# Cross attention of layer 0: the order of TensorE's turn, with the query projection after the second scores and the key projection in the last quarter

## The chip, the cores and the metric

The kernel is one program that runs on the 8 NeuronCores of one Trainium2 chip. The metric is device time in microseconds (us) of the slowest core. The 8 cores sit on two dies of four. Before the change, three runs gave 1305.91 us as their median (1305.85 to 1312.84).

## The reference, cut to what matters

The reference is a decoder of two layers on x of shape (32, 64, 512) with a context of the same shape. Each layer is attention, cross attention and a feed-forward part, each added to its input and normalised. The change lies in the cross attention of layer 0, whose "channels" are the 64 positions of a sequence and whose "time" is the 512 features:

```python
q = Wq @ x + bq;  k = Wk @ cond + bk;  v = Wv @ cond + bv      # 64x64 weights, per sequence
k, v = pad(k, 8 left, 7 right), pad(v, 8 left, 7 right)
dots[b,h,t,w] = sum_d q[b,h,d,t] * k[b,h,d,t+w] * 8**-0.5      # 8 heads of 8 channels, window 16
out[b,h,d,t]  = sum_w softmax(dots)[b,h,t,w] * v[b,h,d,t+w]
x = layernorm(x + Wo @ out + bo)
```

## The kernel before, in words

The rows are cut into 16 tiles of 128 rows, two sequences each (`NT = 16`). Layer 0's two attentions (`attentions0`, from line 603) go through all 16 tiles on every core. First come the turns of the self attention, then those of the cross attention, about 294 to 611 us of the span. A sliding window of 16 is computed as dense blocks: 16 queries by 32 keys (`SPAN`), 32 such blocks per tile, with a band of masks added first.

The cross attention is software-pipelined over turns t (`cross.TURNS`), and each engine has its own hand-written order of work. In turn t the tensor engine, TensorE (PE), works for five tiles at once (from line 1020): scores of tile t+1, output projection of tile t-2, query and key projection of tile t+2, value projection and the transposes of probabilities and values of tile t, and the weighted sum ("attend") of tile t-1.

Two kinds of matmul follow each other there:

- **short ones**: the scores (line 934; a half of a tile, `g` = 0 or 1, is 64 products of 32x64 by 32, which the trace shows as 128 matmuls) and attend (line 964; `phase` 0 or 1, `half` 0 or 1, each quarter 64 matmuls of 32x32 by 64);
- **wide ones**: the four projections, each two matmuls of 128x128 by 512 in the trace (query 899, key 904, value 908, output 973), the two band matmuls ahead of each half of scores (928), and the 128x128 transposes of the probabilities (945), of the values (916) and of pieces of the feed-forward weights (355 and 358).

The order of a turn is: scores g=0, output projection, query projection, scores g=1, key projection, attend (0,0), value projection, attend (0,1), transposed probabilities, transposed values, attend (1,0), attend (1,1), and in turns with a weight piece its transposes. `SECOND_TURNS = (1, 3, ..., 13)` prepare a weight piece, and its transposes come two turns later, so the odd turns 3 to 15 have weight transposes ("weight turns") and the even ones have none ("plain turns").

The other engines follow with orders of their own. VectorE (DVE): maximum and difference of scores g=0 (1299, 1303), residual and moments of tile t-2 (1328, 137 to 141), the same for scores g=1, the weight piece (306 to 317 in odd turns, 401 and 332 to 334 in even ones), three head sums of attend phase 0 (1322, `own_heads`), the softmax sum and its reciprocal (1308, 1313), two extrema (1333, 1334), and the three head sums of phase 1. ScalarE (ACT): exponentials of g=0 (1145), `keep_q` (1118, four masked copies of the query bank), exponentials of g=1, `keep_k` (1126), `keep_v` (1132), `first_heads` phase 0 (1161), two copies of transposed probabilities (1153), a normalisation (170), two copies of transposed values (1139), `first_heads` phase 1, copies of the weight banks. GpSimd (POOL) multiplies the probabilities by the reciprocal (1446).

The projections, the value transposes ("va", "vb") and the weight pieces share two PSUM banks of `ps_w` in turn. The list `USES` (line 498) gives the order of uses; `wait_for_bank` makes use n wait until use n-2 has been copied out. Attend (1,0) and the next quarters wait for the head sums through `o_step` (line 957). SyncE's loads wait for `v_done` and `y_ready` and for the weight buffers in use.

Of the kernel before, what the change touches and what calls it, by code (L numbers as in the profile page):

```python
# [486 lines left out]
class Cross:  # L487
# [7 lines left out]
    CR = 4  # L495
    N_CONST = 16 * 4
    TURNS = range(-1, NT + 3)
    USES = (("y", -2), ("q", 2), ("k", 2), ("v", 0), ("va", 0), ("vb", 0))

    def __init__(self, nc, s, norm, blocks, first_rows, at_weights, at_wide, at_probs, dots, pr, ps_s, ps_o, ps_w):  # L500
        W, QH, SPAN, SLOTS, NBLK = self.W, self.QH, self.SPAN, self.SLOTS, self.NBLK
# [101 lines left out]
def attentions0(nc, base, x_in, x_mid, x_out, ctx, wq, wk, wv, wo, w, k, xq, weights, block_turns, cross_block_turns, first_rows):  # L603
# [6 lines left out]
    with Scope(nc, "a0") as s:  # L610
# [23 lines left out]
        def cut(count):  # L634
# [22 lines left out]
        cross = Cross(nc, s, norm, cross_blocks, first_rows,  # L657
                      w_all[:, :, :, :].rearrange("p e c n -> p (e c n)").bitcast(F32), full[:, :, :].rearrange("p c n -> p (c n)"),
                      pT[:, :, :].rearrange("p (r c) n -> p r c n", r=4), sc_words[:, :], pr_words[:, :, :],
                      ps_s[:, :, :, :, :].rearrange("p j a e k -> p (j a e k)"), ps_r[:, :, :, :].rearrange("p b c n -> p (b c n)"),  # L660
                      ps_qkv[:, :].rearrange("p (b n) -> p b n", b=2))
# [40 lines left out]

        USES = (("o", -1), ("x", 3), ("q", 2), ("k", 2), ("y", -1))

# [29 lines left out]
        with s.block() as block:  # L734
# [64 lines left out]
            def _(pe):  # L799
# [96 lines left out]
                def project_q(turn):  # L896
                    pe.wait_ge(xt_in[(NT + turn) % XR], 16 * ((NT + turn + XR - 1) // XR))
                    cross.wait_for_bank(pe, "q", turn)
                    pe.matmul(cross.bank("q", turn), cross.wts[:, 0, :], xt[:, (NT + turn) % XR, :], start=True, stop=True).then_inc(cross.q_done, 1)  # L899

                def project_k(turn):
                    pe.wait_ge(cross.ct_in[turn % cross.CR], 16 * ((turn + cross.CR - 1) // cross.CR))
                    cross.wait_for_bank(pe, "k", turn)
                    pe.matmul(cross.bank("k", turn), cross.wts[:, 1, :], cross.ct(turn), start=True, stop=True).then_inc(cross.k_done, 1)
# [44 lines left out]
                def cross_attend(turn, phase, half):  # L949
                    if phase == 0 and half == 0:  # L950
                        pe.wait_ge(cross.pT_ready, 2 * turn)
                        pe.wait_ge(cross.vT_ready, 2 * turn)
                    done = 2 * (turn - 1) + phase
                    if done == 0 and half == 0:

                        pe.wait_ge(norm.y_ready, NT)
                    if done and half == 0:
                        pe.wait_ge(cross.o_step, 3 * done)
                    for n in range(4 * half, 4 * half + 4):
                        for r in range(4):  # L960
                            for b in range(2):
                                i = 2 * phase + b
                                part, c, u = slice(32 * i, 32 * i + 32), n // 2, n % 2
                                mm = pe.matmul(cross.ps_o[32 * r:32 * r + 32, b, n, :, :].rearrange("p h a -> p (h a)"),
                                               cross.vT[part, turn % 2, u, c, 32 * r:32 * r + 32], cross.pT(turn)[part, r, c, 64 * u:64 * u + 64],
                                               start=True, stop=True, tile_position=(32 * i, 32 * r))
                    if half == 1:
                        mm.then_inc(cross.o_done, 1)
# [51 lines left out]
                for t in cross.TURNS[2:]:  # L1020
                    if cross.real(t + 1):
                        cross_scores(t + 1, 0)
                    if cross.real(t - 2):
                        cross_output(t - 2)
                    if cross.real(t + 2):
                        project_q(t + 2)
                    if cross.real(t + 1):
                        cross_scores(t + 1, 1)
                    if cross.real(t + 2):
                        project_k(t + 2)  # L1030
                    if cross.real(t - 1):
                        cross_attend(t - 1, 0, 0)
                    if cross.real(t):
                        project_v(t)
                    if cross.real(t - 1):
                        cross_attend(t - 1, 0, 1)
                    if cross.real(t):
                        cross_turn_probs(t)
                    if cross.real(t):
                        turn_v(t)  # L1040
                    if cross.real(t - 1):
                        cross_attend(t - 1, 1, 0)
                        cross_attend(t - 1, 1, 1)
                    if cross.turned_piece(t) is not None:
                        for j in range(cross.blocks.banks(cross.turned_piece(t))):
                            use = cross.blocks.banks_until(cross.turned_piece(t)) + j
                            cross.wait_for_bank(pe, "block", use)
                            cross.blocks.turn(pe, cross.turned_piece(t), cross.bank("block", use).rearrange("p (c n) -> p c n", n=P), ident, 4 * j, 4 * j + 4)
# [5 lines left out]
            def _(act):  # L1054
# [67 lines left out]
                def keep_k(turn):  # L1122
                    act.wait_ge(cross.k_done, turn)
                    if turn > 2:
                        act.wait_ge(cross.scored, 2 * (turn - 2))
                    nc.scalar.activation(cross.kp[:, turn % 2, cross.LEFT:cross.LEFT + D], cross.bank("k", turn), ACT.Identity, bias=cross.bias[:, 1:2]).then_inc(cross.k_ready, 1)
# [7 lines left out]
                def keep_turned_v(turn):  # L1134
                    if turn > 2:
                        act.wait_ge(cross.o_done, 2 * (turn - 2))
                    for u, what in enumerate(("va", "vb")):
                        act.wait_ge(cross.v_turned, 2 * (turn - 1) + u + 1)
                        nc.scalar.copy(cross.vT[:, turn % 2, u, :, :].rearrange("p c n -> p (c n)"), cross.bank(what, turn)).then_inc(cross.vT_ready, 1)
# [16 lines left out]
                def first_heads(turn, phase):  # L1156

                    act.wait_ge(cross.o_done, 2 * (turn - 1) + phase + 1)
                    if phase == 0 and turn > 1:
                        act.wait_ge(cross.y_done, turn - 1)  # L1160
                    nc.scalar.activation(cross.own(phase), cross.found(0), ACT.Copy, scale=cross.head_mask[:, 0:1]).then_inc(cross.o_first, 1)  # L1161
# [52 lines left out]
                for t in cross.TURNS[2:]:  # L1214
                    if cross.real(t + 1):
                        cross_exps(t + 1, 0)
                    if cross.real(t + 2):
                        keep_q(t + 2)
                    if cross.real(t + 1):
                        cross_exps(t + 1, 1)  # L1220
                    if cross.real(t + 2):
                        keep_k(t + 2)
                    if cross.real(t):
                        keep_v(t)
                    if cross.real(t - 1):
                        first_heads(t - 1, 0)
                    if cross.real(t):
                        cross_keep_probs(t, 0)
                        cross_keep_probs(t, 1)
                    if t == 1:  # L1230
                        norm.normed_on_scalar(act, NT)
                    if cross.real(t - 2):
                        if t - 2 > 2:
                            act.wait_ge(cross.ends_ready, t - 4)
                        norm.normed_on_scalar(act, NT + t - 2)
                    if cross.real(t):
                        keep_turned_v(t)
                    if cross.real(t - 1):
                        first_heads(t - 1, 1)
                    if cross.turned_piece(t) is not None:  # L1240
                        n = cross.turned_piece(t)
                        for j in range(cross.blocks.banks(n)):
                            cross.blocks.keep_bank(act, n, j, cross.bank("block", cross.blocks.banks_until(n) + j).rearrange("p (c n) -> p c n", n=P))
                    if cross.turned_piece(t - 1) is not None:
                        n = cross.turned_piece(t - 1)
                        act.wait_ge(cross.blocks.whole_kept, cross.blocks.banks_until(n + 1))
                        cross.blocks.high(act, n)
# [2068 lines left out]
```

## Time and profile before

| | us |
|---|---|
| median of three runs | 1305.91 |
| the profiled execution's own time | 1303.27 |
| its span (slowest core, core 4) | 1301.4 |
| spans of the 8 cores | 1278.9 to 1301.4 |
| PE busy in the span | 1070.4 (82%) |
| DVE busy | 988.4 (76%) |
| ACT busy | 656.4 (50%) |
| POOL busy | 385.2 (30%) |

The times are of one profiled execution on core 4, unless another core is named. A row of the timeline shows the start, the duration, the engine and the line; successive matmuls overlap a little, so the distance between two starts is somewhat less than a duration. The idle time before an operation stands in brackets with what ended it; "issue" there means that the engine waited for nothing that the profile shows. The granted clock is the share of 2.4 GHz that TensorE was allowed, so 0.50 is 1.2 GHz.

### The profile page before, as it was taken

The page shows a single profiled execution, that of the slowest core. Times are in us where ns is not written, and L with a number is a line of the kernel's source. Part 1 is how long each engine was busy: PE and PEld are TensorE (multiplying, and loading weights), DVE is VectorE, ACT ScalarE, POOL GpSimd, SP SyncE. Part 2 cuts the span into 40 slices and gives each one's busy share as a digit, 9 for nine tenths or more (in the row PEclk, how much of TensorE's full clock was granted, in tenths as well). Part 3 has the DMA queues.
Part 4 walks back from the last instruction along what each step waited for, and adds up shares of the span by engine and source line. Part 5 has one row for each costly group of instructions (what it writes and reads, how often), then busy time and mean ns, then how long its engine had stood idle before and what let it go on. Part 6 is the DMA issues. An engine that isn't in the chain of part 4 may idle for free. (4 is left out here: it accounts for less than half of the span.)

```text
span 1301.4 us, 34331 instructions; the slowest of 8 cores (1278.9 to 1301.4 us)
## 1 busy us (share of the span) xinstructions
PE 1070.4 (82%) x14970; PEld 677.2 (52%) x14970; DVE 988.4 (76%) x1464; ACT 656.4 (50%) x964; POOL 385.2 (30%) x301
## 2 busy tenths in 40 slices
PE   5799999978999899995699999995628998946577
PEld 3466666546666666663344444443414765613464
DVE  3898888865788887875776469989982698979764
ACT  2455555574656565653122269978941644423221
POOL 1355444552134324333000022223630011214410
PEclk9798888897988998876699999997757998978579
DMA  5111110131122121101210022262437467411100
GB/s 150 50 50 50 50 50 30 38 99 35 48 67 74 58 66 51 37 16 39 65 41 17 1 89 96 98 182 80 165 69 208 139 200 206 154 27 53 53 11 17
DMA packets 55441, 98.50 MB, mean 76 GB/s; under 512 B 14492, under 2 KB 17660, under 8 KB 53916
## 3 DMA queue, kind: packets, MB, share of 16 engines
q1 hardware_dynamic: 55292, 96.31, 24.5%
q8 instruction: 118, 1.93, 0.6%
q14 instruction: 31, 0.25, 0.1%
HBM read 75.58 MB, written 20.71 MB: 74 GB/s over the span
## 5 line engine op out<-in xcount | busy, mean ns | idle before, releaser
L1825 PE MATMUL f0g_ps_w<-f0x_xqT,f0u_wgu 128*128 128x512 f16 (+1 forms) x1056 | 233.7, 382 | 6.0 <-ACT f0g_up L1887 4.6
L1825 PEld LDWEIGHTS f0g_ps_w<-f0x_xqT,f0u_wgu 128*128 128x128 f16 (+1 forms) x1056 | 105.7, 101 | 129.4 <-ACT f0g_up L1887 7.6
L1446 POOL TENSOR_TENSOR a_pr<-a_pr,a_cross_rs 128x1024 f32<-128x1024 f32 x32 | 60.5, 1910 | 149.0 <-DVE a_cross_rs L1313 149.0
L2104 POOL TENSOR_SCALAR f_inner<-f0g_gate_count,f0g_gate_par 128x512 f32<-128x512 uint16 (+1 forms) x44 | 33.7, 767 | 216.9 <-ACT f0g_gate_count L1877 216.9
L934 PEld LDWEIGHTS a_ps_s<-a_kp,a_full 32*64 32x64 f32 x4096 | 74.9, 151 | 24.1 <-issue 24.1
L1145 ACT ACTIVATE a_pr<-a_sc 128x1024 f32<-128x1024 f32 x32 | 33.9, 1058 | 106.1 <-DVE a_sc L1303 106.0
L934 PE MATMUL a_ps_s<-a_kp,a_full 32*64 32x32 f32 x4096 | 79.5, 233 | 7.2 <-issue 7.2
L819 PE MATMUL a_ps_qkv<-a_w_all,f0w_wd 128*128 128x256 f16 (+1 forms) x384 | 75.9, 363 | 7.2 <-DVE f0w_wd L57 7.2
L1299 DVE TENSOR_REDUCE a_cross_mx<-a_ps_s 128x32 f32<-128x1024 f32 x32 | 39.1, 1222 | 45.5 <-PE a_ps_s L934 45.5
L1866 ACT ACTIVATE f_inner<-f0g_ps_w 128x512 f32<-128x512 f32 (+1 forms) x44 | 26.3, 597 | 91.2 <-PE f0g_ps_w L1825 91.2
L1990 DVE TENSOR_REDUCE f0g_gate_ends<-f_inner 128x1 f32<-128x512 f32 (+1 forms) x44 | 30.1, 683 | 46.4 <-ACT f_inner L1866 46.2
L819 PEld LDWEIGHTS a_ps_qkv<-a_w_all,f0w_wd 128*128 128x128 f16 x384 | 41.3, 108 | 35.2 <-issue 15.2
L1439 POOL TENSOR_TENSOR a_pr<-a_pr,a_rs 128x2048 f32<-128x2048 f32 x16 | 57.9, 3621 | 3.8 <-DVE a_rs L1287 3.8
L1322 DVE SCALAR_TENSOR_TENSOR a_w_all<-a_ps_r,a_head_mask,a_w_all 128x256 f32<-128x256 f32 x96 | 46.3, 482 | 13.5 <-ACT a_w_all L1161 11.0
L892 PE MATMUL a_ps_r<-a_w_all,f0w_wd 128*128 128x512 f16 x192 | 49.5, 413 | 6.6 <-ACT f0w_wd L1065 6.6
L1099 ACT ACTIVATE a_pr<-a_sc 128x2048 f32<-128x2048 f32 x16 | 30.6, 1914 | 38.5 <-DVE a_sc L1278 38.4
L157 POOL TENSOR_TENSOR a_rstd<-a_ve,keep_m_half 128x1 f32<-128x1 f32 x32 | 17.6, 550 | 107.7 <-DVE a_ve L141 107.7
L2594 PE MATMUL m_ps_yo<-h_out_weights,m_aT 128*128 128x512 f16 x192 | 42.8, 379 | 3.5 <-DVE m_aT L57 3.3
L1118 ACT ACTIVATE a_full<-a_ps_qkv,a_q_bias,a_head_mask 128x512 f32<-128x512 f32 x64 | 44.4, 773 | 2.1 <-PE a_ps_qkv L899 1.5
L2543 PE MATMUL m_ps_w<-m_xT,m_wq 128*128 128x256 f16 x384 | 44.4, 273 | 0.0
L1274 DVE TENSOR_REDUCE a_mx<-a_ps_s 128x32 f32<-128x2048 f32 x16 | 36.6, 2289 | 9.2 <-PE a_ps_s L856 9.2
L1428 POOL TENSOR_TENSOR f0w_wd<-f0w_wd 128x512 f32<-128x512 f32 x16 | 20.3, 1268 | 74.0 <-DVE f0w_wd L1267 74.0
(337 smaller groups left out, 2704.4 us busy)
## 6 DMA issues: line engine op xcount, KB each, us to landing
up_scratch<-f0g_up SPq DMA_DIRECT2D x40, 256.0 KB, 2.8
f0x_xqT<-up_scratch SPq DMA_DIRECT2D x10, 1024.0 KB, 4.8
x_after<-a_xn SPq DMA_DIRECT2D x32, 256.0 KB, 2.3
h_stage<-in_latent_q SPq DMA_DIRECT2D x8, 1024.0 KB, 9.6
h_stage<-in_latent_o SPq DMA_DIRECT2D x8, 1024.0 KB, 9.0
a_xt<-in_x SPq DMA_DIRECT2D x16, 256.0 KB, 3.6
a_xt<-x_after SPq DMA_DIRECT2D x16, 256.0 KB, 2.8
f0u_xg<-x_after SPq DMA_DIRECT2D x16, 256.0 KB, 2.6
```

The lines of the kernel that those rows point to most:

```text
L819: mm = pe.matmul(ps_qkv[:, lo:hi], xT[:, m, c, :], w_all[:, n, c, lo:hi], start=(c, m, n) == products[0], stop=(c, m, n) == products[-1])
L892: mm = pe.matmul(bank("y", turn).rearrange("p c n -> p (c n)"), oT[:, m, c, :], w_all[:, n, c, NW:], start=(c, m, n) == products[0], stop= ...
L934: mm = pe.matmul(cross.ps_s[64 * u:64 * u + 64, r, n, :], cross.q[part, turn % 2, 2 * n + u, :, :].rearrange("p h a -> p (h a)"), cross.kp ...
L1118: ins = nc.scalar.activation(cross.q[:, turn % 2, :, h, :], cross.bank("q", turn).rearrange("p (n a) -> p n a", a=cross.W), ACT.Identity, ...
L1274: nc.vector.tensor_reduce(mx[:, :], scores, AX.X, ALU.max).then_inc(mx_ready, 1)
L1299: nc.vector.tensor_reduce(cross.per_row(cross.mx, g), cross.pair(cross.ps_s, g), AX.X, ALU.max).then_inc(cross.mx_ready, 1)
L1322: nc.vector.scalar_tensor_tensor(cross.own(phase), cross.found(h), cross.head_mask[:, h:h + 1], cross.own(phase), ALU.mult, ALU.add).then_ ...
L1439: nc.gpsimd.tensor_tensor(part, part, rs[:, :].unsqueeze(2).broadcast_to([P, NH, S]), ALU.mult).then_inc(probs_ready, 1)
L1446: nc.gpsimd.tensor_tensor(part, part, cross.per_row(cross.rs, g).unsqueeze(2).broadcast_to([P, 2 * cross.SLOTS, cross.SPAN]), ALU.mult).th ...
L1825: mm = pe.matmul(ps_w[0:r, bank, :], wgu[:, a, m, c, it * P:it * P + r], xqT[:, g, b, c, :], start=(c, a, b) == products[0], stop=(c, a, b ...
L2543: mm = pe.matmul(b[:, r * STEP:(r + 1) * STEP], pieces.wq[:, g % 2, m, c, h * HD1:(h + 1) * HD1], xT[:, n, c, :], start=(c, m, n) == produ ...
L2594: mm = pe.matmul(ps_y[:, t, :], aT[:, m, r, 2 * t:2 * t + 2, :].rearrange("p b q -> p (b q)"), pieces.wo[:, g % 2, n, r, :], start=g == 0 ...
```

## The change

On TensorE the query projection of tile t+2 goes from between the output projection and scores g=1 to behind scores g=1, the place of the key projection. The key projection of tile t+2 goes behind attend (1,0), so that it stands between the two quarters of phase 1. The turn is then: scores, output, scores, query, attend, value, attend, transposes of probabilities and values, attend, key, attend, and the weight transposes if there are any. The list of bank uses is changed to match. On ScalarE `keep_k` moves behind the copies of the transposed values, ahead of `first_heads` phase 1, and `first_heads` phase 0 moves ahead of `keep_v`. Nothing is added or removed.

```diff
@@ class Cross
-    USES = (("y", -2), ("q", 2), ("k", 2), ("v", 0), ("va", 0), ("vb", 0))
+    USES = (("y", -2), ("q", 2), ("v", 0), ("va", 0), ("vb", 0), ("k", 2))
@@ block.tensor
                         cross_output(t - 2)
-                    if cross.real(t + 2):
-                        project_q(t + 2)
                     if cross.real(t + 1):
                         cross_scores(t + 1, 1)
                     if cross.real(t + 2):
-                        project_k(t + 2)
+                        project_q(t + 2)
                     if cross.real(t - 1):
                         cross_attend(t - 1, 0, 0)
...
                     if cross.real(t - 1):
                         cross_attend(t - 1, 1, 0)
+                    if cross.real(t + 2):
+                        project_k(t + 2)
+                    if cross.real(t - 1):
                         cross_attend(t - 1, 1, 1)
@@ block.scalar
                         cross_exps(t + 1, 1)
-                    if cross.real(t + 2):
-                        keep_k(t + 2)
+                    if cross.real(t - 1):
+                        first_heads(t - 1, 0)
                     if cross.real(t):
                         keep_v(t)
-                    if cross.real(t - 1):
-                        first_heads(t - 1, 0)
...
                         keep_turned_v(t)
+                    if cross.real(t + 2):
+                        keep_k(t + 2)
                     if cross.real(t - 1):
                         first_heads(t - 1, 1)
```

## Rows read from the trace of the kernel before

**Rows 1.** The page: granted clock of TensorE in 40 equal slices of the span, in tenths.

```profile
PEclk9798888897988998876699999997757998978579
```

**Rows 2.** Windows: length, busy us (x instructions) of PE, PEld, DVE, ACT, POOL; then clock, DMA share, GB/s.

```profile
342.37:569.62 227.25, 208.68 (x6635) 148.40 (x6634) 188.88 (x258) 137.94 (x207) 79.73 (x62) 0.91 0.18 56
436.05:455.05 19.00, 17.01 (x553) 12.50 (x548) 16.41 (x21) 11.10 (x16) 7.08 (x6) 0.90 0.27 83
455.05:474.42 19.37, 17.81 (x562) 12.62 (x560) 15.41 (x22) 11.94 (x19) 6.24 (x5) 0.92 0.14 45
```

**Rows 3.** Windows: end of a weight turn; end of the next, plain turn; what follows it.

```profile
430.80:436.00 5.20, 4.13 (x188) 3.34 (x170) 3.61 (x7) 2.35 (x6) 3.96 (x3) 1.00 0.15 54
...
447.90:451.30 3.40, 2.50 (x154) 1.83 (x157) 3.37 (x4) 2.16 (x5) 0.67 (x1) 1.00 0.27 91
451.40:458.10 6.70, 6.28 (x116) 4.35 (x109) 4.54 (x7) 0.72 (x2) 5.48 (x3) 0.50 0.01 2
```

**Rows 4.** Timeline of PE: start us, us; first half of a turn at full clock.

```profile
436.05 1.13 PE L973 MATMUL a_ps_qkv<-a_w_all,a_wts 128*128 128x512 f32 x2
437.02 1.02 PE L899 MATMUL a_ps_qkv<-a_xt,a_wts 128*128 128x512 f32 x2
...
440.40 1.12 PE L904 MATMUL a_ps_qkv<-a_more_ct,a_wts 128*128 128x512 f32 x2
441.45 0.85 PE L964 MATMUL a_ps_r<-a_w_all 32*32 32x64 f32 x64
442.47 1.12 PE L908 MATMUL a_ps_qkv<-f0u_xg,a_wts 128*128 128x512 f32 x2 [0.17 <-ACT a_full L1118]
```

**Rows 5.** Timeline of PE: the end of that plain turn and the start of the next.

```profile
447.83 1.00 PE L964 MATMUL a_ps_r<-a_w_all 32*32 32x64 f32 x77 [0.50 <-DVE a_w_all L1322]
449.73 0.74 PE L964 MATMUL a_ps_r<-a_w_all 32*32 32x64 f32 x51 [0.91 <-issue]
450.41 0.60 PE L928 MATMUL a_ps_s<-a_band,a_ident 128*128 128x512 bf16 x2
...
453.41 1.71 PE L934 MATMUL a_ps_s<-a_kp,a_full 32*64 32x32 f32 x54 [0.42 <-issue]
455.05 2.08 PE L973 MATMUL a_ps_qkv<-a_w_all,a_wts 128*128 128x512 f32 x2
456.92 1.63 PE L899 MATMUL a_ps_qkv<-a_xt,a_wts 128*128 128x512 f32 x2
```

**Rows 6.** Timeline of PE: idle stretches at the ends of two other plain turns.

```profile
413.19 1.07 PE L934 MATMUL a_ps_s<-a_kp,a_full 32*64 32x32 f32 x49 [1.12 <-issue]
...
489.36 0.46 PE L964 MATMUL a_ps_r<-a_w_all 32*32 32x64 f32 x15 [1.82 <-issue]
```

**Rows 7.** Timeline of PE: weight transposes at the end of a weight turn.

```profile
470.17 1.14 PE L358 MATMUL a_ps_qkv<-keep_ident,a_rnd 128*128 128x128 f32 x8
471.51 0.55 PE L358 MATMUL a_ps_qkv<-keep_ident,a_rnd 128*128 128x128 f32 x3 [0.20 <-ACT a_whole L416]
```

**Rows 8.** Timeline of DVE: plain turn (first three rows), weight turn (last).

```profile
436.17 1.23 DVE L1299 TENSOR_REDUCE a_cross_mx<-a_ps_s 128x32 f32<-128x1024 f32 x1 [1.66 <-PE a_ps_s L934]
...
446.25 1.52 DVE L1322 SCALAR_TENSOR_TENSOR a_w_all<-a_ps_r,a_head_mask,a_w_all 128x256 f32<-128x256 f32 x3
...
451.60 1.51 DVE L1322 SCALAR_TENSOR_TENSOR a_w_all<-a_ps_r,a_head_mask,a_w_all 128x256 f32<-128x256 f32 x3
...
466.44 1.52 DVE L1322 SCALAR_TENSOR_TENSOR a_w_all<-a_ps_r,a_head_mask,a_w_all 128x256 f32<-128x256 f32 x3 [0.69 <-ACT a_w_all L1161]
```

**Rows 9.** Timeline of ACT in the plain turn of rows 4 and 5.

```profile
439.65 2.77 ACT L1118 ACTIVATE a_full<-a_ps_qkv,a_q_bias,a_head_mask 128x512 f32<-128x512 f32 x4
443.05 1.06 ACT L1145 ACTIVATE a_pr<-a_sc 128x1024 f32<-128x1024 f32 x1 [0.63 <-DVE a_sc L1303]
444.01 0.67 ACT L1126 ACTIVATE a_kp<-a_ps_qkv,a_bias 128x512 f32<-128x512 f32 x1
...
448.20 1.07 ACT L1139 COPY a_w_all<-a_ps_qkv 128x512 f32<-128x512 f32 x2
```

## The prediction

> **What bounds the kernel now.** I read the views in this order: the page, windows over the stage, the windows at the ends of two turns, then the timelines of TensorE, VectorE and ScalarE in one turn. The page's row of the granted clock is below 10 in most slices of the stage (slices 9 to 18), although TensorE hardly stands still there [rows 1]. The twelve turns 3 to 14, from the output projection at 342.37 us to the one at 569.62, last 227.25 us, of which TensorE is busy 208.68 and VectorE 188.88, at a clock of 0.91 [rows 2]. So TensorE is the bound, with VectorE close behind it. One pair of turns (a weight and a plain one) lasts 227.25 / 6 = 37.88 us.
>
> The loss has a place. At the end of the weight turn the clock stays at 1.00; at the end of the plain turn it is 1.00 until about 451.3 and then 0.50 for 6.7 us [rows 3]. That repeats: each of the six plain turns 4 to 14 ends in such a drop, no weight turn does. What TensorE does before the drop is short matmuls: 128 of attend from 447.83, the band, then the scores, until the output projection at 455.05, with idle stretches of 0.91 and 0.42 us between [rows 5]. The weight turn has the same run, but 11 wide transposes stand in it for 1.9 us (470.17 to 472.06) [rows 7]. So I read the drop as the answer to a long run of short matmuls and idle time with nothing wide inside. While the clock is low, the output projection takes 2.08 us instead of 1.13, and 54 score matmuls 1.71 us, which makes 4.05 for 128, against 2.05 at full clock [rows 4, 5].
>
> **The change, part by part.** I count from the start of the output projection (time 0 of a turn, 436.05 in rows 4) at full clock.
>
> *The query projection* now follows scores g=1. The key projection stood at 440.40; without the query's 0.9 us ahead of it, that place comes at 439.5, so the query starts at 3.45 and ends at 4.55 instead of 2.0 [rows 4]. Scores g=1 come 0.9 us earlier, but VectorE is busy until then anyway at full clock: nothing gained. The value projection no longer waits for `keep_q` (0.17 us, at most a few tenths a turn) [rows 4], but the transposed values now wait for `keep_v`, which lies behind it: nothing either.
>
> *ScalarE's chain.* `keep_q` began at 3.60 (439.65) and can now begin at 4.7. From there to the copies of the transposed values took 448.20 - 439.65 = 8.55 us; of that the wait of 0.63 goes, since VectorE's difference is now ready first, and so does `keep_k` (0.6), which moves behind: 7.3 [rows 9]. The first of the two copies takes 0.55. In the new list the key's bank is that of "va", two uses before, so the key can't start before 4.7 + 7.3 + 0.55 = 12.55, say 12.6. The head sums of phase 0 release attend (1,0) at 447.77 (11.7), which ends at about 12.5 [rows 5, 8]. In the plain turn the two meet; in the weight turn VectorE's share is shorter and TensorE will stand for about 1 us ahead of the key. Behind the key on TensorE's queue are attend (1,1), the weight transposes and the next scores, and VectorE waits for those.
>
> *The plain turn* is then 12.6 + key 1.05 + attend (1,1) 0.8 + band and scores 2.5 = 16.95 us [rows 4, 5]. VectorE works without a wait from 436.17 to 453.11, which is 16.95, and 0.1 for the hand-over makes 17.05 [rows 8]; this is the larger. The idle stretch at the end of the plain turn was 0.91 + 0.42 here, 1.12 and 1.82 in two others, 1.42 on average of the three [rows 5, 6]. It can vanish, since the key gives 1.05 us in which nothing short is consumed, or stay whole: between 0 and 1.42, and I take 0.5, since the key covers most of it. The plain turn: 17.55.
>
> *The weight turn* has the same 16.95 and the transposes' 1.9: 18.85 [rows 7]. The pair is 36.4 without any drop, 1.48 less than now. Turns 1 to 14 project queries and keys, seven pairs: -10.4 us.
>
> *The drops.* The run from key to output projection is attend 0.8, band and scores 2.5 and the idle 0.5, 3.8 us where it was 7.2 (447.83 to 455.05). It is shorter, not gone, so I expect drops in 3 pairs of 7. What one costs has two bounds. If the output projection and the band behind it bring the clock back: 0.95 and 0.45, which delay the query and thereby the whole chain by 1.4 us [rows 4, 5]. If not, scores g=1 (+2.0) and the query (+0.95) run low too: 4.4 us. Now the output and query projections stand together, 3.8 us wide at low clock, and end the drop; the change parts them, so the long form is real. I take 2.4, nearer to the short, since now the clock returns within the two projections [rows 3]. 3 x 2.4 = 7.2, so the sum is -10.4 + 7.2 = -3.2 us.
>
> *Transposes.* In the trace they hold the clock: the weight turn's end is at 1.00 [rows 3, 7]. The Trainium skill, TensorE: Matmul & The Clock Gate, Part 4: PE-mode transpose, says that transposes do not count as work for the clock in the way matmuls do. By that the ends of weight turns are as exposed as the others, and they would see 3 more drops, another 7.2 us (+4.0 in all, 1309.9 on the scale of the median). The trace speaks against it here, and I go by the trace.
>
> *What costs nothing.* `first_heads` phase 0 ahead of `keep_v` swaps two operations of about the size of `keep_k` (0.67) [rows 9] on an engine with slack there; VectorE is still on the weight piece. If that cover were gone, it would cost some 0.6 a turn. `keep_k` (0.67) runs beside attend (1,1) (0.8); behind it waits `first_heads` phase 1, which needs attend (1,1) anyway. If it came later, scores g=0 would wait for it, a tenth or two. SyncE's loads follow `v_done` and `y_ready`, which come no later; POOL's order is unchanged.
>
> The profiled execution took 1303.27 us, 2.64 less than the median. -3.2 gives 1300.1 on its scale and **1302.7** on that of the median.
>
> **The rivals.**
> 1. *The drops vanish.* For it: the run is halved. Against: 3.8 us of short work and idle time stay together. -10.4 us: 1295.5.
> 2. *Slower: the drops stay.* Mechanism: what fells the clock is the idle stretch at the end of the plain turn, which all six have [rows 5, 6] and which stays at 1.42, together with a recovery that the parted projections make longer. Price: 7 x 0.92 for the idle time, 7 x 2.4 for drops, less 10.4: +12.8, so 1318.7; with the long form in every pair +26.8, 1332.7. It decides from about 4 drops of 7 at that idle time. Against it: the idle time needs to survive the key's 1.05 us. The Trainium skill, TensorE: Matmul & The Clock Gate, HAM oscillation, puts oscillation down to idle gaps of TensorE; by that rule spreading wide work among the short does nothing by itself, and this rival's time would follow. The weight turns speak against it in part: their ends have idle time too (PE is busy 4.13 of the 5.20 us up to 436.00) and keep 1.00 [rows 3].
> 3. *ScalarE's chain doesn't bind and the drops vanish.* Then the weight turn's key follows attend (1,0) at once, 1.1 us earlier: -10.4 - 7.7, so 1287.8. Against: the copy that frees the bank came at 448.20 already in the old order [rows 9].
> 4. *No net change.* The key's time in the last quarter gives back exactly what the clock returns: 1305.9.
>
> **How the numbers follow.** Forecast (some drops left) 0.42, own range 1297 to 1310; rival 1 0.20; rival 2 0.22; rival 3 0.10; rival 4 0.06. One per cent is 13 us, about what a measurement of this kernel can tell from no change. Faster than 1292.8: all of rival 3 and half of rival 1 (an idle time of 0 instead of 0.5 takes off another 3.5 us), 0.20. Slower than 1319.0: 0.17 of rival 2 and a little of the forecast, 0.18. Between: 0.62. The range 1290 to 1320 leaves out most of rival 3 and the upper half of rival 2, about 0.2.
>
> **What would show it.** In the trace after: the key (line 904) stands between two runs of 64 attend matmuls and starts about 12.6 us after the output projection, later in weight turns than attend (1,0) ends, released by ACT a_w_all line 1139; `keep_q` starts at about 4.7. Full-clock pairs last about 36.4 us. The clock falls in about three plain turns, near the end of scores g=0, and each drop is either short or reaches to the transposed probabilities. I am wrong if the key never waits for ScalarE, if the clock falls in places other than the end of the plain turn (ahead of the key, say, where TensorE will now stand idle), or if the number of drops is still six or seven.

## The result, and the profile after

The changed kernel took 1320.31 us (median of 19 runs), the kernel before 1313.71 us beside it (median of 19). In some runs of either kernel the cores of a die are slower at a lower clock; the medians hold these runs and the ratio leaves them out. The ratio is **1.0088, 95% interval 1.0052 to 1.0124**: slower by 0.9%, some 11.6 us. Forecast was -3.2 us.

The granted clock over the page's 40 slices after, which answers [rows 1]:

```profile
PEclk9888888988687997998599999997767999977689
```

The eleventh slice (328 to 361 us), in which the stage's second turn runs, is at 6 where it was at 9. Windows of the changed kernel on its slowest core, core 5 (columns as in [rows 2]): from the first band matmul to the output projection of turn 3, which I call the opening, and turns 3 to 14:

```profile
296.40:352.00 55.60, 49.68 (x1302) 33.69 (x1302) 32.21 (x36) 22.78 (x31) 14.02 (x9) 0.75 0.09 29
352.02:587.80 235.78, 216.25 (x6634) 150.75 (x6633) 188.99 (x258) 140.16 (x207) 77.20 (x60) 0.89 0.17 54
```

The opening of the kernel before, on core 4:

```profile
293.70:342.37 48.67, 42.34 (x1302) 31.40 (x1302) 32.31 (x36) 22.53 (x31) 12.39 (x9) 0.86 0.11 33
```

And turns 3 to 14 of the changed kernel on core 2, which had hardly any low clock:

```profile
348.10:566.60 218.50, 198.62 (x6635) 138.67 (x6634) 188.28 (x258) 138.98 (x207) 77.78 (x61) 0.98 0.18 58
```

So the same code needs 218.5 us on one core and 235.8 on another, and the clock (0.98 and 0.89) goes with it. The table has the means of such windows over all eight cores, for each kernel. Low time is the time at half the clock, that is length x (1 - clock) x 2. A drop is one unbroken stretch of it that begins in turns 3 to 14. "Clean" turns have none of it.

| kernel, means over 8 cores | opening us | turns 3-14 us | low time there us | drops there per core | of these over 13 us | clean plain / weight turn us |
|---|---|---|---|---|---|---|
| before | 48.4 | 228.2 | 46.5 | 6.5 | 0.75 | 17.25 (4 turns) / none |
| after | 54.3 | 229.2 | 33.1 | 2.75 | 1.4 | 17.63 / 18.45 |
| e3_opening | 51.0 | 230.7 | 35.4 | 3.25 | 1.6 | 17.55 / 18.44 |
| e1_key_only | 51.8 | 227.8 | 30.6 | 5.9 | 0.6 | 17.39 / 18.23 |
| e8_key_from_turn_3 | 47.7 | 227.9 | 29.5 | 6.1 | 0.6 | 17.33 / 18.27 |
| e6_key_only_turned_first | 50.2 | 225.7 | 37.7 | 6.0 | 0.5 | 17.24 / 17.73 |
| e2_query_only | 49.3 | 233.4 | 51.4 | 6.5 | 1.6 | 17.41 / 18.05 (1 turn) |
| e4_wide_behind_output | 55.7 | 231.0 | 26.5 | 3.5 | 0.75 | 18.02 / 18.72 |
| e5_wide_before_scores | 50.5 | 218.7 | 19.3 | 3.1 | 0.25 | 17.49 / 17.52 |
| e7_band_ahead | 47.9 | 223.8 | 34.9 | 5.0 | 1.25 | 17.58 / 17.60 |
| e10_twice_again | 49.9 | 217.2 | 17.0 | 3.25 | 0 | 17.41 / 17.49 |
| e9_ahead_and_twice | 50.1 | 217.2 | 13.1 | 2.6 | 0.25 | 17.53 / 17.86 |
| e11_twice_after_plain | 49.4 | 221.0 | 25.9 | 4.0 | 0.1 | 17.52 / 17.47 |

One execution of each kernel stands behind a row, and cores of one kernel differ by several us, so a difference of 1 us or 2 in the longer column decides nothing. The rest of the stage (turn 15 to its end) took 39.0 us before and 37.9 after. The whole stage: before 311.6 to 318.8 us (mean 315.5), after 309.5 to 330.5 (mean 321.4). The mean is 5.9 us longer, the slowest core of the eight 11.7, about the measured loss; how far that agreement carries is said under the third point below.

The opening in the timeline of TensorE, changed kernel, core 5:

```profile
308.14 2.07 PE L934 MATMUL a_ps_s<-a_kp,a_full 32*64 32x32 f32 x128
310.14 0.61 PE L928 MATMUL a_ps_s<-a_band,a_ident 128*128 128x512 bf16 x2
310.67 0.66 PE L934 MATMUL a_ps_s<-a_kp,a_full 32*64 32x32 f32 x30
311.50 1.70 PE L934 MATMUL a_ps_s<-a_kp,a_full 32*64 32x32 f32 x98 [0.16 <-issue]
313.12 1.79 PE L899 MATMUL a_ps_qkv<-a_xt,a_wts 128*128 128x512 f32 x2
...
320.22 1.09 PE L916 MATMUL a_ps_qkv<-keep_ident,a_full 128*128 128x128 f32 x8 [0.94 <-ACT a_full L1133]
323.31 1.68 PE L904 MATMUL a_ps_qkv<-a_more_ct,a_wts 128*128 128x512 f32 x2 [2.00 <-ACT a_w_all L1140]
325.81 1.01 PE L928 MATMUL a_ps_s<-a_band,a_ident 128*128 128x512 bf16 x2 [0.82 <-issue]
```

Turn 1 has neither an output projection nor an attend. Without the query between them, the two halves of the scores follow each other with only the band between. The key waits 2.00 us for ScalarE's copy (line 1140), and the next scores stand still for another 0.82: in the program they wait for `keep_k`, and nothing is left to put between. The band of these next scores takes 1.01 us at low clock instead of 0.59. In this execution every core had a drop of 17 or 20.5 us that began between 308 and 325 us. Low time in the opening was 12.9 us before and 26.3 after, as means of the cores. Within either kernel the opening gets longer by 0.32 to 0.34 us with each us of low time, so by an estimate from these rows 4.4 of the 5.9 us that the opening lost are the clock's; the rest is not split further.

A clean stretch of the changed kernel on core 2, TensorE at the end of a weight turn, and ScalarE beside it:

```profile
396.31 0.85 PE L964 MATMUL a_ps_r<-a_pT,a_w_all 32*32 32x64 f32 x64
398.31 1.10 PE L904 MATMUL a_ps_qkv<-a_more_ct,a_wts 128*128 128x512 f32 x2 [1.14 <-ACT a_w_all L1140]
399.34 0.85 PE L964 MATMUL a_ps_r<-a_pT,a_w_all 32*32 32x64 f32 x64
400.12 1.09 PE L355 MATMUL a_ps_qkv<-keep_ident,a_rnd 128*128 128x128 f32 x8
...
403.80 1.13 PE L973 MATMUL a_ps_qkv<-a_w_all,a_wts 128*128 128x512 f32 x2
```

```profile
397.54 1.11 ACT L1140 COPY a_w_all<-a_ps_qkv 128x512 f32<-128x512 f32 x2
399.44 0.69 ACT L1127 ACTIVATE a_kp<-a_ps_qkv,a_bias 128x512 f32<-128x512 f32 x1 [0.79 <-PE a_ps_qkv L904]
```

The key stands 1.14 us still until the first of the two copies of the transposed values is done, as forecast (about 1 us). Over all clean turns of the eight cores it stands still for 1.03 us in weight turns and for 0.40 in plain ones. The following plain turn runs from 403.80 to 420.89, 17.1 us.

A drop, on core 5: the windows ahead of it and of it, then TensorE inside:

```profile
502.30:508.10 5.80, 5.14 (x242) 3.50 (x242) 5.13 (x7) 3.55 (x7) 3.04 (x2) 0.99 0.16 58
508.10:525.10 17.00, 16.54 (x297) 11.01 (x298) 11.14 (x16) 6.85 (x9) 4.01 (x4) 0.50 0.09 34
```

```profile
505.70 1.83 PE L934 MATMUL a_ps_s<-a_kp,a_full 32*64 32x32 f32 x110
508.56 0.84 PE L934 MATMUL a_ps_s<-a_kp,a_full 32*64 32x32 f32 x18 [1.04 <-issue]
509.34 2.08 PE L973 MATMUL a_ps_qkv<-a_w_all,a_wts 128*128 128x512 f32 x2
511.21 1.06 PE L928 MATMUL a_ps_s<-a_band,a_ident 128*128 128x512 bf16 x2
512.20 3.64 PE L934 MATMUL a_ps_s<-a_kp,a_full 32*64 32x32 f32 x128
515.77 2.08 PE L899 MATMUL a_ps_qkv<-a_xt,a_wts 128*128 128x512 f32 x2
517.77 1.18 PE L964 MATMUL a_ps_r<-a_pT,a_w_all 32*32 32x64 f32 x64
518.88 2.08 PE L908 MATMUL a_ps_qkv<-a_more_ct,a_wts 128*128 128x512 f32 x2
...
521.99 3.45 PE L945 MATMUL a_ps_s<-keep_ident,a_pr 128*128 128x128 f32 x16
```

It begins at the end of scores g=0. The output projection and the band don't end it, and from there on TensorE works at half the clock until the transposed probabilities. The kernel before had most drops over with output and query projection, or soon after [rows 3, 5]: 46 of its 52 lasted 10.2 us or less.

### The profile page after: what moved, and what is told of

It reads as the page before. It is cut to its first block and busy times, and to the rows that moved or that the text cites. A ratio compares the mean times of both kernels' runs of the same rounds, so it can differ in the third digit from the quotient of the medians.

```text
span 1311.6 us, 34331 instructions; the slowest of 8 cores (1288.6 to 1311.6 us)
## 1 busy us (share of the span) xinstructions
PE 1087.6 (83%) x14970; PEld 682.9 (52%) x14970; DVE 988.5 (75%) x1464; ACT 659.2 (50%) x964; POOL 384.5 (29%) x301
## 5 line engine op out<-in xcount | busy, mean ns | idle before, releaser
L1867 ACT ACTIVATE f_inner<-f0g_ps_w 128x512 f32<-128x512 f32 (+1 forms) x44 | 26.3, 597 | 90.3 <-PE f0g_ps_w L1826 90.3
L1100 ACT ACTIVATE a_pr<-a_sc 128x2048 f32<-128x2048 f32 x16 | 30.6, 1913 | 38.5 <-DVE a_sc L1279 38.4
L2544 PEld LDWEIGHTS m_ps_w<-m_xT,m_wq 128*128 128x128 f16 x384 | 39.0, 102 | 5.9 <-issue 0.6
```

The lines of the kernel that those rows point to most:

```text
L2544: mm = pe.matmul(b[:, r * STEP:(r + 1) * STEP], pieces.wq[:, g % 2, m, c, h * HD1:(h + 1) * HD1], xT[:, n, c, :], start=(c, m, n) == produ ...
```

## The experiments

Theory A: the loss comes from the query's move (the opening, and drops that are not ended early). Theory B: it comes from the key's wait for ScalarE. On what fells the clock: theory C, the run of short matmuls; theory D, the idle stretch in it. The ratios are to the kernel before, run on the same chip.

**e1_key_only.** Against the changed kernel:

```diff
                     if cross.real(t - 2):
                         cross_output(t - 2)
+                    if cross.real(t + 2):
+                        project_q(t + 2)
                     if cross.real(t + 1):
                         cross_scores(t + 1, 1)
-                    if cross.real(t + 2):
-                        project_q(t + 2)
```

> Only the key projection moves to the last quarter (with its ScalarE copy and the list of bank uses); the query projection stays between the output projection and scores g=1. Theory A (the loss comes from the query's move: both halves of the scores side by side in turns 1 and 2, and output and query parted, so that a drop of the clock is not ended early): the opening of the stage, from the first band matmul to the output projection of turn 3, is back at about 48.4 us (mean of the cores before; 54.3 in the changed kernel), drops last 6.8 us or less instead of 17, and the time is 5 to 12 us under the kernel before (ratio 0.991 to 0.996). Theory B (the loss comes from the key's wait for ScalarE's copies in the last quarter): the wait stays, and the time is 4 to 12 us above before (1.003 to 1.009).

Measured: 1.0016 (0.9995 to 1.0037), between the two. Of 5.9 drops a core 0.6 are long, as theory A says. The run on core 3, ahead of, in and behind such a drop:

```profile
368.30:372.30 4.00, 3.32 (x131) 2.54 (x132) 2.29 (x5) 1.41 (x2) 4.00 (x3) 1.00 0.01 4
372.40:375.70 3.30, 3.30 (x6) 0.89 (x4) 3.23 (x4) 1.28 (x2) 0.95 (x1) 0.50 0.02 5
375.80:379.00 3.20, 3.20 (x194) 2.95 (x194) 1.37 (x3) 2.35 (x4) 0.81 (x2) 1.00 0.58 169
```

The clock falls within the output projection, and the query right behind it brings it back in 3.4 us. But the opening is 51.8 us, not 48.4, and the gain that A promised is missing: the key costs something too. Low time is 30.6 us, hardly less than the 33.1 of the changed kernel, since the key also left a gap where it had stood. Core 4, TensorE ahead of and in such a place, then the windows ahead of the drop and in it:

```profile
523.22 2.07 PE L934 MATMUL a_ps_s<-a_kp,a_full 32*64 32x32 f32 x128
525.21 0.32 PE L964 MATMUL a_ps_r<-a_pT,a_w_all 32*32 32x64 f32 x10
526.30 0.77 PE L964 MATMUL a_ps_r<-a_pT,a_w_all 32*32 32x64 f32 x54 [0.77 <-issue]
527.00 1.65 PE L908 MATMUL a_ps_qkv<-f0u_xg,a_wts 128*128 128x512 f32 x2
```

```profile
520.90:527.40 6.50, 5.73 (x203) 3.86 (x200) 6.11 (x8) 3.73 (x5) 2.81 (x3) 1.00 0.26 83
527.50:530.90 3.40, 3.40 (x72) 2.14 (x71) 3.03 (x7) 2.11 (x3) 0.00 (x0) 0.50 0.01 2
```

Scores g=1 and attend (0,0) now follow each other with nothing wide between. Of this kernel's 47 drops 26 begin in the middle of a turn, 5 to 10 us after the output projection, in weight turns as in plain ones; it is the same in e8 and e6 (28 of 49, 29 of 48), which also leave that place empty. Before it was 1 of 52, and none of 22 in the changed kernel, where the query stands there.

**e2_query_only.** Against the kernel before:

```diff
-                    if cross.real(t + 2):
-                        project_q(t + 2)
                     if cross.real(t + 1):
                         cross_scores(t + 1, 1)
+                    if cross.real(t + 2):
+                        project_q(t + 2)
                     if cross.real(t + 2):
                         project_k(t + 2)
```

> Only the query projection moves behind scores g=1, with the key projection right behind it; bank uses and ScalarE's order as before the change. Theory A: the opening costs 6 us more than before, the run of short matmuls in the last quarter is whole again, so that there are as many drops as before (one a pair) and most are long: 12 to 35 us above before (ratio 1.009 to 1.027). Theory B: at most 3 us above before (1.002), since the key no longer waits for ScalarE.

Measured: 1.0126 (1.0092 to 1.0159), the slowest of all. As many drops as before, 6.5 a core, of which 1.6 over 13 us and 1.5 more of 10 us. The opening costs 0.9 us instead of the expected 6: in it the query's place alone does little.

**e3_opening.** Against the changed kernel:

```diff
+                    if cross.real(t + 2) and not cross.real(t - 2):
+                        project_q(t + 2)
                     if cross.real(t + 1):
                         cross_scores(t + 1, 1)
-                    if cross.real(t + 2):
+                    if cross.real(t + 2) and cross.real(t - 2):
                         project_q(t + 2)
```

> The changed kernel, with the query projection back between the two halves of the scores in turns 1 and 2 alone, which have no output projection. Theory A: the drop of 17 to 20 us at about 322 us of the span goes, the opening is back at 48 to 49 us, and the time is 5 to 6 us under the changed kernel, about 1.003 to 1.005 of before. Theory B: as the changed kernel, 1.007 to 1.010 of before.

Measured: 1.0029 (0.9998 to 1.0060); the changed kernel with its 1.0088 did not run beside it. The opening went from 54.3 to 51.0 us, short of the expected 48 to 49, its low time from 26.3 to 18.0, and turns 3 to 14 stayed as they were (230.7). So the query's place in turns 1 and 2 is worth 3.3 us in the presence of the moved key.

**e8_key_from_turn_3.** Against e1_key_only (the list of bank uses and ScalarE's `keep_k` follow):

```diff
+    FIRST_USES = (("y", -2), ("q", 2), ("k", 2), ("v", 0), ("va", 0), ("vb", 0))
...
+                    if cross.real(t + 2) and t <= 2:
+                        project_k(t + 2)
                     if cross.real(t - 1):
                         cross_attend(t - 1, 0, 0)
...
-                    if cross.real(t + 2):
+                    if cross.real(t + 2) and t > 2:
                         project_k(t + 2)
```

> e1_key_only with turns 1 and 2 in the old order. If the key's share of the longer opening is its place in turns 1 and 2 (there the next scores wait for its copy with no attend between), the opening is back at 48 to 49 us from 51.8, and the time is 3 us under e1_key_only: ratio 0.998 to 1.000. If the opening was longer for the clock's sake alone (the drops at 282 to 322 us), it stays at 51 to 52 us.

Measured: 0.9985 (0.9933 to 1.0037). The opening is 47.7 us, as before, with 11.1 us of low time where e1_key_only has 20.4: the key in the last quarter of turns 1 and 2 made it 4.1 us longer. With 3.3 for the query that is 7.4, somewhat more than the 5.9 seen; the two overlap.

**e6_key_only_turned_first.** Against e1_key_only:

```diff
+                    if cross.real(t):
+                        keep_turned_v(t)
                     if t == 1:
                         norm.normed_on_scalar(act, NT)
...
-                    if cross.real(t):
-                        keep_turned_v(t)
                     if cross.real(t + 2):
                         keep_k(t + 2)
```

> The key projection alone in the last quarter, as in e1_key_only, and ScalarE's two copies of the transposed values moved ahead of the normalisation (0.7 us), which frees the key's bank that much earlier. If the wait for that copy holds up TensorE in most turns, turns 3 to 14 get 0.5 us a turn shorter at equal low time, 4 to 6 us together (ratio 0.996 to 0.999 of before). If the wait is hidden under something else (VectorE's head sums), the time stays that of e1_key_only, 1.000 to 1.003.

Measured: 0.9999 (0.9953 to 1.0045), which does not separate the two expectations. The clean turns do: the weight turn goes from 18.23 to 17.73 us, the plain one from 17.39 to 17.24. The key's own wait in clean weight turns goes from 0.78 to 0.11 us. So the wait for the copy holds up weight turns by about 0.5 us. What was gained went at the end of the stage, which took 42.3 us against 38.8. The normalisation comes later there, and low time is 21.8 us against 17.0; which of the two costs the time is not shown.

**e4_wide_behind_output** is the changed kernel with the edit of e5 below, for g=1 instead of g=0.

> The changed kernel with the two band matmuls ahead of scores g=1 issued twice (the mask is added twice, which leaves the softmax as it is): 0.5 us more wide work a turn right behind the output projection. Theory A: drops in turns 3 to 14 last 3.4 to 6.8 us instead of 13.7 to 20.5, and what the extra work costs (at most 0.5 us in 16 turns, 8 us, part of it under VectorE) is about given back: 1.003 to 1.010 of before, with the twelve turns 3 to 14 at 222 us or less on every core. Theory B: drops as in the changed kernel and 0.5 us a turn more: 1.012 to 1.016.

Measured: 1.0055 (1.0016 to 1.0094). Long drops became rarer (0.75 a core instead of 1.4 to 1.6, one execution each) but were not gone, and the 222 us on every core were missed (221.6 to 239.2). Clean turns grew by 0.4 and 0.3 us. So half a microsecond behind the output projection seems to help a drop to end, and does not make sure of it.

**e5_wide_before_scores.** Against the kernel before:

```diff
-                    for r in (2 * g, 2 * g + 1):
-                        pe.matmul(cross.ps_s[:, r, :, :], ident16[:, :], ...,
-                                  start=True, stop=False)
+                    for again in range(2 if g == 0 else 1):
+                        for r in (2 * g, 2 * g + 1):
+                            pe.matmul(cross.ps_s[:, r, :, :], ident16[:, :], ...,
+                                      start=again == 0, stop=False)
```

> The kernel before, with the two band matmuls ahead of scores g=0 issued twice (the mask is added twice, the softmax stays as it is): 0.5 us more wide work a turn in the long run of short matmuls, the idle stretches left alone. Theory C (a run of short matmuls without wide ones fells the clock): time at the low clock in turns 3 to 14 falls from 46 us (mean of the cores before) to 25 or less, and at 0.39 us lost per us of low clock that gives back 8 us, against at most 6 us of extra work: ratio 0.996 to 1.001. Theory D (the idle stretch at the end of the plain turn fells it): low time stays at 40 to 50 us, ratio 1.003 to 1.006.

Measured: 0.9943 (0.9888 to 0.9999). Low time fell from 46.5 to 19.3 us. This speaks for C and against D, and the timeline of core 5 at the end of a plain turn shows a case (then the clock of the same stretch):

```profile
524.21 0.31 PE L965 MATMUL a_ps_r<-a_w_all 32*32 32x64 f32 x6 [0.61 <-issue]
524.45 1.04 PE L929 MATMUL a_ps_s<-a_band,a_ident 128*128 128x512 bf16 x4
525.42 1.94 PE L935 MATMUL a_ps_s<-a_kp,a_full 32*64 32x32 f32 x117
527.89 0.42 PE L935 MATMUL a_ps_s<-a_kp,a_full 32*64 32x32 f32 x11 [0.53 <-issue]
528.23 1.13 PE L974 MATMUL a_ps_qkv<-a_w_all,a_wts 128*128 128x512 f32 x2
```

```profile
524.40:528.20 3.80, 3.27 (x138) 2.44 (x132) 2.99 (x6) 1.82 (x3) 3.22 (x2) 1.00 0.02 4
528.20:531.00 2.80, 2.80 (x37) 1.30 (x37) 2.62 (x3) 0.14 (x1) 2.80 (x2) 1.00 0.02 6
```

The idle stretches are there, 0.61 and 0.53 us, nearly as long as the 0.91 and 0.42 of [rows 5], and the clock stays at 1.00.

**e10_twice_again** is the same kernel once more.

> The same kernel as e5_wide_before_scores, to see whether its gain (0.9943, interval up to 0.9999) holds beside other runs of the kernel before: 0.991 to 0.998 if it is real, 0.999 to 1.002 if it was the chip's mood.

Measured: 0.9942 (0.9908 to 0.9976). The gain is real; low time was 17.0 us, turns 3 to 14 took 217.2. Over all eight cores, every one of the 48 ends of plain turns had a drop before; in e5 25 of 48 and in e10 26 of 48 have none. The ends that keep the clock have idle stretches too, 1.4 us in sum on average and single ones up to 1.43. But those that lose it have more: their longest stretch is 1.2 to 1.3 us on average, against 0.8 to 0.9 in those that keep it. Before, ends fell whose longest stretch was 0.8 to 0.9 us. So the wide work decides in many ends, and idle time has a share in the others.

**e7_band_ahead.** Against the kernel before; `band_ahead` holds the wait for `pT_ready` and the two band matmuls, as they stood in `cross_scores`:

```diff
+                    if turn < 4 or g not in (1,):
+                        band_ahead(turn, g)
...
                         cross_attend(t - 1, 1, 0)
+                    if cross.real(t + 2) and cross.real(t - 1):
+                        band_ahead(t + 2, 1)
+                    if cross.real(t - 1):
                         cross_attend(t - 1, 1, 1)
```

> The kernel before, with nothing moved but the two band matmuls of scores g=1 of tile t+2: from turn 2 on they are issued between attend (1,0) and attend (1,1) of the turn before. No projection moves, no bank changes, no work is added, and what they wait for (the copies of the transposed probabilities) is done by then. Theory C: the run of short matmuls in the last quarter is cut as by the key, without the key's wait for ScalarE: low time in turns 3 to 14 falls from 46 us to 20 to 35, the intercept stays at 210 us, the ratio is 0.991 to 0.997. Theory D: nothing changes, 0.999 to 1.002.

Measured: 0.9961 (0.9907 to 1.0014). Low time 34.9 us, at the upper end of what was expected, and the clean weight turn is 17.60 us: to cut the run without a bank costs the weight turn nothing like what the key does (18.45). The interval of the ratio includes no change.

**e9_ahead_and_twice** has the edits of e5 and e7 together.

> e7_band_ahead and e5_wide_before_scores together: band matmuls of scores g=1 between attend (1,0) and (1,1) from turn 2 on, and those of g=0 issued twice (the mask is added twice). If wide work in the last quarter is what the clock wants, low time in turns 3 to 14 is under the 19 us of e5_wide_before_scores, and the ratio to before is 0.990 to 0.995. If the two cut the same drops, it is as e5_wide_before_scores alone, 0.993 to 0.997.

Measured: 0.9933 (0.9906 to 0.9960). Low time 13.1 us, turns 3 to 14 took 217.2: the two cut mostly the same drops.

**e11_twice_after_plain** is e5 with `2 if g == 0 and turn % 2 == 0 else 1`.

> The kernel before, with the band matmuls of scores g=0 issued twice for even tiles alone, which are the scores at the end of plain turns (the mask is added twice there). Weight turns have their transposes there. If the end of the plain turn is the only place where the clock falls, low time is as in e5_wide_before_scores (about 19 us) with half the extra work: ratio 0.990 to 0.996. If drops move to the ends of weight turns, low time is 25 us or more and the ratio 0.995 to 0.999.

Measured: 0.9924 (0.9886 to 0.9962), 1298.71 us beside 1309.31. Low time 25.9 us, with 221.0 us for turns 3 to 14: more drops than e10, half the added work. The low time fits the second expectation and the ratio the first. The drops did not move to the ends of weight turns: 6 begin there, 5 in e10, against 24 and 20 at the ends of plain turns. e10, e9 and e11 are faster than the kernel before, and their intervals overlap, so which is best stays open.

## Why the prediction was wrong, point by point

**Right in the trace.** The clock falls to half, mostly at the end of plain turns (19 of 22 drops), and there are 2.75 drops a core in turns 3 to 14, where the forecast had 3 in seven pairs. The clean pair: 17.63 + 18.45 = 36.1 us, forecast 36.4 (17.55 + 18.85). ScalarE's chain: `keep_q` starts at 4.8 us of a clean turn (forecast 4.7) and the key at 12.6 to 12.7 (forecast 12.6), released by the copy of the transposed values; the wait in weight turns, forecast "about 1 us", is 1.03 on average. The reading on which the change rests, a long run of short matmuls and idle time with nothing wide inside, holds: wide work put into the run halves the drops at these ends (e5, e10), and wide work taken out of another place brings drops there (e1, e6, e8). The Trainium skill, TensorE: Matmul & The Clock Gate, HAM oscillation, puts a clock that falls again and again down to idle gaps of TensorE, in its example waits for DMA between groups of matmuls. Here the longest idle stretch at such an end is 0.4 to 2.4 us, and ends that keep the clock have them as well as ends that lose it, so the measurement decides against idle gaps as the whole cause. The Trainium skill, TensorE: Matmul & The Clock Gate, Part 4: PE-mode transpose, has transposes not count as work for the clock; the runs speak against it, as the trace before did. The ends of weight turns, with their transposes, kept 1.00 in 45 of 48 cases before, those of plain turns in none, and the long drop above ends within the 3.45 us of transposed probabilities. Two things stay open there: the ends of weight turns also have less idle time (0.5 us on average against 1.9), and the trace lists these transposes as MATMUL, without showing in which mode they run.

**The step that failed first: "Turns 1 to 14 project queries and keys, seven pairs: -10.4 us."** Turns 1 and 2 are no pair like the others. They have no output projection, turn 1 has no attend, and both moves hurt there. The opening went from 48.4 to 54.3 us, +5.9 where the sum had -1.5. e3 and e8 put 3.3 of it down to the query and 4.1 to the key, and in both the low time goes with it: in the changed kernel a drop of 17 or 20.5 us stands there on every core. The place was to be read from the code's own conditions (`cross.real(t - 2)`), and the sum went by one turn of the middle.

**The second: the price of a drop, the term "I take 2.4".** The mechanism was right, down to the long form. But of 22 drops in turns 3 to 14 over the eight cores 11 were long, and the price was too low. Across the cores of the changed kernel and of e3_opening, turns 3 to 14 get longer by 0.37 us with each us of low time; a straight line through the 16 pairs of values fits closely (correlation 0.97). That is 6.3 us for a drop of 17, where the bound was 4.4 (with 2.0 for what scores g=1 lose at low clock, which by 3.64 against 2.07 us is 1.6), and 33.1 x 0.37 / 2.75 = 4.5 a drop on average. The bound followed only the query's delay into ScalarE's chain, and left out that the end of scores g=0 and, behind the query, attend, value and transposes run low as well. With 4.5 the twelve turns come to 6 x 36.1 + 2.75 x 4.5 = 229.0; measured 229.2, and before 228.2. Nothing was gained in the middle of the stage, where the sum had -2.7.

**The third, not in the sum at all: the slowest of eight.** Before, each core had 6 or 7 drops, mostly short, and the cores' stage times lay within 7.2 us. After, a core has 1 to 4, half of them long, and they lie within 21 us. The mean rose by 5.9 us and the maximum by 11.7. These are two executions, and the one before was an even one: its slowest core lay 8.3 us above the mean of the eight, over the whole span. In the 12 runs of the changed kernel that enter the ratio the slowest core lies 14.2 us above the mean of the eight. In the 61 runs of the kernel before that enter the ratios of the experiments it is 11.4 us (10.0, 11.2 and 13.4 in the three groups of runs). So the wider spread is worth about 3 us of the 11.6, an estimate across groups that did not run together. The other 8 to 9 lie in the mean core, of which this one execution shows 5.9; where the rest lies stays open.

**The rivals.** The slower one had its sign, but its cause only in part: the idle stretches alone do not fell the clock, and the drops did become rarer. Its other half, the recovery that the parted projections make longer, is what happened; e1 against the changed kernel shows it (0.6 long drops a core with the query in place, 1.4 without), though the low time of the two is nearly the same. The gain of a fully clean stage had to be compared with a kernel before that had the same drops taken out: its few clean plain turns take 17.25 us, and e10, which hardly differs from it otherwise, has 17.41 and 17.49. So the moves cost a clean weight turn nearly 1 us for good, of which e6 puts 0.5 down to the key's wait for the copy, and e1_key_only, with the query back in its place, only breaks even.

## What to carry to other kernels

Where TensorE's clock falls in runs of small matmuls, first price what holds it: two redundant wide matmuls in the right place (0.5 us a turn, with no bank and no copy of their own) gained 0.6 to 0.8%, where moving two projections lost 0.9%, since a projection carries its bank, its copy and the queue behind it. And wide work that is moved leaves a gap: with the key gone from ahead of attend, more than half of the drops of e1_key_only stood there. Look also at what ends a drop: wide work that stands together does, and parting it turns short drops into long ones. Walk through the first turns of a pipeline on their own, and ask of any rare, large event what the slowest of the cores will see of it.

## What the runs showed of the hardware

A microsecond at 1.2 GHz cost 0.34 to 0.55 us of stage time, by the slope of turns 3 to 14 over the eight cores of each kernel. TensorE was busy for 16.54 of 17.00 us at half the clock, in the drop shown above, without getting it back. The 128 score matmuls took 3.64 us at low clock against 2.07 at full, the wide projection 2.08 against 1.13. The clock stayed at 2.4 GHz over idle stretches of 0.61 and 0.53 us in the run of short matmuls of e5 shown above, and fell right behind that of e1_key_only on core 3, where TensorE stood idle for 0.68 of the 4.00 us; e5 had 0.5 us more wide work in it. That more work made the kernel faster was not expected at this size: e10 issues 32 band matmuls more and its median is 7.2 us lower.
